# Context attention with a clamp: scores, clips and maxima of 16 heads taken in halves of eight

## The diff under test

In the clamped layer the scores for the maximum are made in two halves of eight heads, both into banks 2 and 3. Half 0 of sample `s + 2` and half 1 of the turned scores of sample `s + 1` are made in slot `s`. The clips of the second half come first and stand between the two maxima, and the exponentials follow that order. The layer without a clip keeps its order.

```diff
-        s_ps, mx = k.sig("scores_made", NT, NI), k.sig("max_found", 2 * NT, NI)
+        s_ps, mx = k.sig("scores_made", 2 * NT if clip else NT, NI), k.sig("max_found", 2 * NT, NI)
...
-        plain = k.sig("plain_scores_made", NT, NI) if clip else None
+        plain = k.sig("plain_scores_made", 2 * NT, NI) if clip else None
...
+                def half_scores(s, half, g):
+
+                    e, t = divmod(s, TG)
+                    if half == 0 and t == 0:
+                        pe.wait_ge(masked.sem, masked.upto(e + 1, g))
+                        pe.wait_ge(k_in.sem, k_in.upto(e + 1, g))
+                    pe.wait_ge(mx.sem, mx.upto(2 * s + half, g))
+                    for j in range(4):
+                        for rg in (2 * half, 2 * half + 1):
+                            rows = slice(32 * rg, 32 * rg + 32)
+                            mm = pe.matmul(k.ps[:, SS + 2 + rg % 2, j * nk:(j + 1) * nk],
+                                           qm[rows, e % 2, j, t * P:(t + 1) * P],
+                                           k_sb[rows, e % 2, t * nk:(t + 1) * nk], start=True, stop=True)
+                    mm.then_inc(s_ps.sem, 1)
+
+                def half_turned(s, half, g):
+
+                    e, t = divmod(s, TG)
+                    pe.wait_ge(ex.sem, ex.upto(2 * s - half, g))
+                    for rg in (2 * half, 2 * half + 1):
+                        rows = slice(32 * rg, 32 * rg + 32)
+                        mm = pe.matmul(half_bank(rg), k_sb[rows, e % 2, t * nk:(t + 1) * nk],
+                                       qm[rows, e % 2, :, t * P:(t + 1) * P], start=True, stop=True)
+                    mm.then_inc(plain.sem, 1)
+
+                def add_half(s, half, g):
+                    pe.wait_ge(nm_in.sem, nm_in.upto(s + 1, g))
+                    pe.wait_ge(clipped.sem, clipped.upto(2 * s + 2 - half, g))
+                    for rg in (2 * half, 2 * half + 1):
+                        rows = slice(32 * rg, 32 * rg + 32)
+                        mm = pe.matmul(half_bank(rg), ones_b[rows, 0:nk],
+                                       turned[rows, s % 2, :, :].rearrange("p j n -> p (j n)"), start=False, stop=True,
+                                       skip_group_check=True)
+                    mm.then_inc(st_ps.sem, 1)
...
+                def body_by_halves(g, first, last):
+                    for s, e, t, before, after, round_before, round_after in slots(first, last):
+                        if s > 1 or not first:
+                            pe.wait_ge(nm_in.sem, nm_in.upto(s + 1, g))
+                            turn_back(s - 2, g)
+                        half_turned(s, 0, g)
+                        if after:
+                            half_scores(s + 1, 1, g)
+                        add_half(s, 1, g)
+                        if before:
+                            outputs(s - 1, g)
+                        if t == 2 and round_before:
+                            turn_outputs(e - 1, g, round_after)
+                        if after:
+                            half_turned(s + 1, 1, g)
+                            if s + 2 < NT or not last:
+                                half_scores(s + 2, 0, g)
+                        add_half(s, 0, g)
+                        if first and s == 1:
+                            pe.wait_ge(raw_in.sem, raw_in.upto(1))
+                        if after:
+                            turn_max(s + 1, g)
+                        if t == 0 and round_after:
+                            pe.wait_ge(v_in.sem, v_in.upto(e + 1, g))
+                            pe.wait_ge(ready.sem, ready.upto(e + 2, g))
+                            project_q(e + 1, g)
+                        if t == 1 and round_after:
+                            project_k(e + 1, g)
+                        if t == 2 and round_before:
+                            project_out(e - 1, g)
+                        if t == 3 and round_after:
+                            pe.wait_ge(k_in.sem, k_in.upto(e + 2, g))
+                            pe.wait_ge(added.sem, added.upto(e, g))
+                            project_v(e + 1, g)
...
+                if clip:
+                    half_scores(0, 0, 0)
+                    half_scores(0, 1, 0)
+                    half_turned(0, 1, 0)
+                    half_scores(1, 0, 0)
+                    turn_max(0, 0)
+                    groups(pe, body_by_halves)
...
+                        if clip:
+                            exps(s, g, (1,))
...
-                        exps(s, g)
+                        exps(s, g, (0,) if clip else (0, 1))
...
+                def top(s, g, halves=(0, 1)):
                     dve.wait_ge(split.sem, split.upto(s - 1, g))
-                    for half in range(2):
+                    for half in halves:
+                        if clip:
+                            dve.wait_ge(s_ps.sem, s_ps.upto(2 * s + half + 1, g))
+                        elif half == 0:
+                            dve.wait_ge(s_ps.sem, s_ps.upto(s + 1, g))
+                        at = SS + (2 if clip else 2 * half)
                         dve.tensor_reduce(negmax[:, s % 2, 8 * half:8 * half + 8].rearrange("p (a h) -> p a h", a=2),
-                                          k.ps[:, SS + 2 * half:SS + 2 * half + 2, 0:4 * nk]
+                                          k.ps[:, at:at + 2, 0:4 * nk]
                                           .rearrange("p a (h n) -> p a h n", n=nk), X, ALU.max,
                                           negate=True).then_inc(mx.sem, 1)
...
+                    if clip and 1 in halves:
                         m = negmax[:, s % 2, :]
                         dve.wait_ge(mx.sem, mx.upto(2 * s + 2, g))
                         dve.tensor_scalar(m, m, clip, -clip, ALU.min, ALU.max).then_inc(top_in.sem, 1)
...
-                def clip_scores(s, g):
-                    for half in range(2):
-                        at = (SS, TT)[half]
-                        both = k.ps[0:nk, at:at + 2, :].rearrange("p a n -> p (a n)")
-                        dve.wait_ge(plain.sem, plain.upto(s + 1, g))
-                        dve.tensor_scalar(both, both, clip, -clip, ALU.min, ALU.max).then_inc(clipped.sem, 1)
+                def clip_scores(s, half, g):
+                    at = (SS, TT)[half]
+                    both = k.ps[0:nk, at:at + 2, :].rearrange("p a n -> p (a n)")
+                    dve.wait_ge(plain.sem, plain.upto(2 * s + 2 - half, g))
+                    dve.tensor_scalar(both, both, clip, -clip, ALU.min, ALU.max).then_inc(clipped.sem, 1)
...
+                def body_by_halves(g, first, last):
+                    for s, e, t, before, after, round_before, round_after in slots(first, last):
+                        if after:
+                            top(s + 1, g, (0,))
+                        clip_scores(s, 1, g)
+                        if t == 3 and round_before:
+                            add(e - 1, g, group_before(e, g), (0, 1))
+                        if after:
+                            top(s + 1, g, (1,))
+                        clip_scores(s, 0, g)
+                        if s > 1 or not first:
+                            scale_outputs(s - 2, g)
+                        if t == 3 and round_before:
+                            add(e - 1, g, group_before(e, g), (2, 3))
+                        if after:
+                            take_max(s + 1, g)
```

More of the change, by code:

```diff
@@ L652, in scores_turned @@
                     pe.wait_ge(ex.sem, ex.upto(2 * s, g))
-                    if not clip:
-                        pe.wait_ge(nm_in.sem, nm_in.upto(s + 1, g))
+                    pe.wait_ge(nm_in.sem, nm_in.upto(s + 1, g))
                     for rg in range(4):
@@ L657, in scores_turned @@
                         mm = pe.matmul(half_bank(rg), k_sb[rows, e % 2, t * nk:(t + 1) * nk],
-                                       qm[rows, e % 2, :, t * P:(t + 1) * P], start=True, stop=bool(clip))
-                    if clip:
-                        mm.then_inc(plain.sem, 1)
+                                       qm[rows, e % 2, :, t * P:(t + 1) * P], start=True, stop=False)
                 def add_max(s, g):
                     for rg in range(4):
-                        if clip and rg % 2 == 0:
-                            pe.wait_ge(nm_in.sem, nm_in.upto(s + 1, g))
-                            pe.wait_ge(clipped.sem, clipped.upto(2 * s + rg // 2 + 1, g))
                         rows = slice(32 * rg, 32 * rg + 32)
                         mm = pe.matmul(half_bank(rg), ones_b[rows, 0:nk],
-                                       turned[rows, s % 2, :, :].rearrange("p j n -> p (j n)"), start=False, stop=True,
-                                       skip_group_check=bool(clip))
+                                       turned[rows, s % 2, :, :].rearrange("p j n -> p (j n)"), start=False, stop=True)
                         if rg % 2:
@@ L726, in body @@
                         scores_turned(s, g, after)
```

(33 more changed lines are left out.)

## What the kernel has to compute

```python
def _L0_xattn_ref(query, key_value, Wq, bq, Wk, bk, Wv, bv, Wo, bo):
    ...
    q = (query @ Wq + bq).reshape(B, Nq, H, D).transpose(0, 2, 1, 3)
    k = (key_value @ Wk + bk).reshape(B, Nkv, H, D).transpose(0, 2, 1, 3)
    v = (key_value @ Wv + bv).reshape(B, Nkv, H, D).transpose(0, 2, 1, 3)
    attn = jnp.einsum('bhqd,bhkd->bhqk', q, k) * scale
    attn = jnp.clip(attn, -CLAMP, CLAMP)
    attn = jax.nn.softmax(attn, axis=-1)
    ...
    x = jnp.einsum('bhqk,bhkd->bqhd', attn, v).reshape(B, Nq, Cq)
    return x @ Wo + bo
...
    x = x + jnp.tanh(g_xattn[0]) * _L0_xattn_ref(_layernorm(x, axis=-1), ctx_768, ...)
```

## Where the time went without the edit

| what | value |
|---|---|
| median of 3 runs | 7363.01 us (7348.23 to 7371.53) |
| the profiled execution's own time | 7370.52 us |
| its span in the profile | 7368.7 us |
| mean granted clock of TensorE | 0.923 |
| TensorE matmul (PE) busy | 6331.6 us, 86% |
| VectorE (DVE) busy | 5302.1 us, 72% |
| ScalarE (ACT) busy | 3678.9 us, 50% |
| GpSimd (POOL) busy | 1935.5 us, 26% |
| clips of the scores (L851), 128 in all | 162.1 to 642.0 us from the span's start |

### Its profile

The page is one execution under the profiler, slowest core; times in us unless marked ns, Lnnn a source line. Parts: engine busy times, 40 slices in busy tenths (PEclk is TensorE's granted clock), DMA queues, the critical chain, the costliest instruction groups (busy, mean ns, idle before and its releaser), DMA issues. The chain is left out here.

```text
span 7368.7 us, 183755 instructions
## 1 busy us (share of the span) xinstructions
PE 6331.6 (86%) x72812; PEld 4305.9 (58%) x72812; DVE 5302.1 (72%) x12921; ACT 3678.9 (50%) x7765; POOL 1935.5 (26%) x3818
## 2 busy tenths in 40 slices
PE   2886799999999999998576969999996989999691
PEld 1544466666666666665444745677774767777471
DVE  7786677777777777776998568677777768777642
ACT  1333355555555555555454442566663456666320
POOL 1220233333333333332233300000002651000147
PEclk8897899999999999999677889999997999999796
DMA  1000000000000000000000100000002310000232
GB/s 43 2 2 2 19 2 2 2 2 2 2 3 2 2 2 2 2 2 2 4 1 1 52 16 2 1 1 1 1 1 81 81 44 12 1 2 1 77 95 82
DMA packets 93428, 121.43 MB, mean 16 GB/s; under 512 B 16642, under 2 KB 62211, under 8 KB 92259
## 3 DMA queue, kind: packets, MB, share of 16 engines
q1 hardware_dynamic: 75330, 74.60, 3.2%
q0 software_dynamic: 17280, 35.42, 2.1%
HBM read 71.31 MB, written 38.80 MB: 15 GB/s over the span
## 5 line engine op out<-in xcount | busy, mean ns | idle before, releaser
L837 DVE TENSOR_REDUCE ga_max<-ps 128x8 f32<-128x1024 f32 (+1 forms) x1152 | 1348.2, 1212 | 266.7 <-PE ps L635 250.1
L780 ACT ACTIVATE nx_all<-ps 128x1024 f32<-128x1024 f32 (+1 forms) x1152 | 1123.8, 1021 | 609.2 <-PE ps L668 603.1
L856 DVE TENSOR_TENSOR ga_turned<-ps,cols 128x512 bf16<-128x512 bf16 x576 | 398.3, 691 | 555.5 <-PE ps L642 555.5
L635 PE MATMUL ps<-ga_k,nx_all 32*128 32x128 f32 (+1 forms) x18432 | 692.2, 287 | 23.2 <-issue 22.2
L657 PE MATMUL ps<-nx_all,ga_k 32*128 32x512 f32 (+1 forms) x4608 | 664.9, 647 | 3.0 <-DVE ga_max L837 3.0
L562 POOL TENSOR_TENSOR nx_all<-ga_q,cols 128x512 f32<-128x512 f32 x576 | 587.3, 1041 | 293.8 <-ACT ga_q L787 293.8
L774 ACT COPY ga_raw<-ps 128x256 f32<-128x256 f32 x576 | 214.6, 373 | 888.6 <-PE ps L697 884.4
L635 PEld LDWEIGHTS ps<-ga_k,nx_all 32*128 32x128 f32 x18432 | 585.2, 190 | 115.3 <-issue 68.4
L689 PE MATMUL ps<-nx_all,ga_v 128*18 128x128 f32 (+1 forms) x18432 | 633.8, 279 | 5.2 <-ACT nx_all L780 5.2
L1211 DVE TENSOR_REDUCE wa_sums<-wa_p 128x4 f32<-128x480 f32 x512 | 332.5, 649 | 349.8 <-ACT wa_p L1153 349.2
L579 POOL TENSOR_TENSOR ga_parts<-ga_max,ones 128x16 bf16<-128x16 f32 x576 | 128.1, 222 | 1663.6 <-DVE ga_max L837 1383.1
(11 more groups left out here) (488 smaller groups left out, 12881.5 us busy)
## 6 DMA issues: line engine op xcount, KB each, us to landing
answered_in_order<-nx_all SPq DMA_DIRECT2D x39, 256.0 KB, 2.0
cv_h<-conv_rows SPq DMA_DIRECT2D x8, 1024.0 KB, 5.9
kept_rows<-nx_all SPq DMA_DIRECT2D x2, 4096.0 KB, 17.3
answered<-nx_all SPq DMA_DIRECT2D x32, 256.0 KB, 2.1
answered_early<-nx_all SPq DMA_DIRECT2D x28, 256.0 KB, 2.5
wa_w<-in_a_w SPq DMA_DIRECT2D x2, 2048.0 KB, 8.1
nxT_all<-in_m_w SPq DMA_DIRECT2D x2, 2048.0 KB, 18.9
out<-x_all SPq DMA_DIRECT2D x8, 512.0 KB, 3.2
```

The source lines that it names most:

```text
L635: mm = pe.matmul(k.ps[:, SS + rg, j * nk:(j + 1) * nk], qm[rows, e % 2, j, t * P:(t + 1) * P], k_sb[rows, e % 2, t * nk:(t + 1) * nk], sta ...
L780: act.activation(pT[0:nk, s % 2, 8 * half:8 * half + 8, :].rearrange("p h n -> p (h n)"), k.ps[0:nk, at:at + 2, :].rearrange("p a n -> p ( ...
L837: dve.tensor_reduce(negmax[:, s % 2, 8 * half:8 * half + 8].rearrange("p (a h) -> p a h", a=2), k.ps[:, SS + 2 * half:SS + 2 * half + 2, 0 ...
L856: dve.tensor_tensor(turned[:, s % 2, :, :], bc(k.ps[:, SO, 256:320].bitcast(BF).unsqueeze(1), [P, 4, P]), bc(k.cols[:, 8:12].unsqueeze(2), ...
```

## Timing with the edit

The kernel needs nearly the same time, 0.48% less.

The changed kernel takes 7329.81 us (median, 7329.23 to 7332.66) against 7363.01 us before: the ratio is 0.9952, with a 95% interval of 0.994 to 0.9963. It is faster by about 33 us. (One of 19 executions of the kernel before in the later comparison took 18752.97 us, with a mean granted clock of 0.483, and is left out of every ratio.) The profiled execution's span went from 7368.7 to 7327.7 us, by 41.0 us.

A forecast was written before the change was run, and what follows sets the result against it. The prediction took VectorE, busy 374.6 of 470 us, as the engine to beat in the context attention. A gain of 0.1 us in each of 64 slots, 6 us, gave 7357 us, between 7315 and 7397 us.

The forecast's parts named there:

- The two waits would mostly go: Context attention: VectorE's waits for scores before the maximum (33.0 us) and turned scores before the clip (28.0 us) mostly go.
- the wait for the turned maximum stayed: Context attention: VectorE's 26.1 us wait stays, since the turned maximum still stands behind the second clip and its addition.
- Each pair, a turned half beside a scores half, would overlap and take about 1.3 us: TensorE, context attention: halves on two of four row groups each run side by side, about 1.3 us a pair.
- The rival: Context attention: halves do not overlap, pairs take 2 us, 0.6 us a slot, 7400 us; slower by over 0.3%: chance 0.27.
- An undisturbed slot would close at 6.85 us against 6.8: Context attention: a slot without longer waits takes some 6.85 us from scores to scores, against 6.8 us before.
- what follows is as long as before: Slot after the second pair, ending near 5.2 us: adding maxima, turning and copying the next ones keep their length.
- Slots in which one of these waits was longer would gain 0.2 us or so, and all slots 0.1 us on average: Context attention: slots with a longer scores or turned-scores wait gain 0.2 us or so; overall 0.1 us a slot, 6 us.
- Slow stretches of the clock would hit a slot that now hangs more on TensorE: Context attention: TensorE, busy 393 of 470 us at mean clock 0.90, makes slow stretches hit the slot; no size given.
- The change would act only in the context attention: Whole kernel: the change acts only in the context attention's 64 slots, one for each sample.

## Review

### Why the prediction was right in direction and range, and wrong in its terms

The prediction was 7357 us, 6 us under the kernel before, in a range of 7315 to 7397 us. Measured: 7329.81 us, 33 us faster. The range held it by luck: the gain of the new order and that of the clock were both missed, by 22 to 25 and by some 30 us in the change's favour, and a loss of 26.5 us in another layer was missed too. With only the two lines that cause this loss put back, the kernel took 7296.42 us, 19 us below the range.

**The main cause.** The experts began 65.6 us earlier in the trace, and 63.1 us of this lie in the clamped layer, between its first and its last copy of the turned maxima (479.1 us before, 416.0 after); of the rest, the layer's start takes 2.9 us more and its end 5.4 us less. The 63.1 us have two parts of nearly one size. One is the new order: VectorE no longer waits for scores before the first maximum or for turned scores before a clip. The other is TensorE's clock: its granted clock in the layer rose from 0.90 to 1.00. A kernel with the old order and one overwritten matmul of 320 columns ahead of each projection, which fills the first of TensorE's two waits in a slot, kept the clock at 1.00 and needed 448.4 us. So 30.7 us are what the clock gives, net of the filler's own cost, and the other 32.4 us are what separates the two orders at full clock, some 4 us of filler among them. The new order itself keeps the clock up; which part of it does so was not tried apart. Against all this stand 26.5 us lost in the layer of the experts.

**The two waits would mostly go: right.** VectorE's waits for the scores and for the turned scores were 61 us together in 470 us; after, they came to 8.5 us in 390 us, and the wait for the turned maximum stayed, 20.2 us, as was said.

**Each pair, a turned half beside a scores half, would overlap and take about 1.3 us: right for the second pair of a slot.** It takes 1.17 us, where its halves take 1.12 and 1.15 us when they run nearly apart. The first pair takes 1.79 us, as its scores half waits for the first maximum. With the scores half moved out of the second pair, behind the turn of the maxima, the kernel took 7373.0 us, 43 us more: the gain of the order hangs on these scores being made there. The rival, 0.6 us a slot slower because halves don't overlap, had no part.

**An undisturbed slot would close at 6.85 us against 6.8: wrong.** It closes at 6.46 us. The second pair was placed well (it starts about 4.0 us into the slot and ends at 5.1), and it does end after the second clip, by 0.16 us. The step that failed is "what follows is as long as before". That stretch of the old slot held the 0.43 us for which VectorE waited for the next scores, the very wait that had just been counted as gone. These are the clips and the next maximum of the old slot (start us, us, engine, line, operation, and the idle time before it with its releaser):

```profile
408.85 2.37 DVE L851 TENSOR_SCALAR ps<-ps 120x1024 f32<-120x1024 f32 x2
413.21 2.22 DVE L837 TENSOR_REDUCE ga_max<-ps 128x8 f32<-128x960 f32 x2 [0.43 <-PE ps L635]
```

From the end of the second clip to the next maximum it was 413.21 - 411.22 = 1.99 us before; in the changed kernel the second clip ends at 407.74 us and the next maximum starts at 409.22, 1.48 us later. The gain of a wait that is taken away has to be taken from the chain too, not only from the list of waits.

**Slots in which one of these waits was longer would gain 0.2 us or so, and all slots 0.1 us on average: wrong, with the step before 22 to 25 us too little.** The other two slots of an undisturbed round went from 7.24 and 7.17 us to 6.56 us each. VectorE's 0.44 us before the clips of the third is gone, and the two additions of the fourth now stand where VectorE would wait. A round of four slots fell from 28.0 to 26.0 us, so by my estimate the order alone is worth about 31 us over 16 rounds, or 0.5 us a slot; the 32.4 us between the filled kernel and the changed one, less the filler's 4, give 28 us.

**Slow stretches of the clock would hit a slot that now hangs more on TensorE: wrong, and the largest term.** The clock was taken as a burden that stays. In the trace before, it fell where TensorE had just waited: at 417 to 419 us TensorE was busy for 1.26 of 2 us, and for the next 3 us the granted clock was 0.53, half of 2.4 GHz for nearly all of it, with TensorE busy throughout; 26 of the layer's 63 slots took over 8 us, mostly 8.5 instead of 7.2. Not every such wait did it: in the two slots ahead, with waits of 0.39 and 0.70 or 0.71 us, the clock stayed at 1.00. That the idle time matters is shown by the matmul that fills the first of the two waits of a slot, with which the clock stayed up. The Trainium skill, "TensorE: Matmul & The Clock Gate", section "HAM oscillation — how this bites in real kernels", describes a loop that waits for a DMA in every turn, is throttled again by it and pays the price in every turn, and another kernel whose clock goes back and forth because TensorE is idle very briefly, but often, between groups of matmuls. This trace agrees with the second: each single wait was 0.45 or 0.71 us, and slow slots came in 13 of 16 rounds. A wait of TensorE that seemed free, since VectorE paced the slot, cost about 1.3 us in the slot behind it.

**The change would act only in the context attention: wrong, by 26.5 us.** In the rewritten `top` the wait for the scores stands behind the wait for the split of the maxima, and so also in the 512 slots of the unclamped layer. VectorE's idle time before the maximum grew from 0.50 to 0.57 us. Three of four slots became 0.07 us longer, from 4.98, 5.59 and 4.92 us to 5.05, 5.66 and 4.99 us, and the fourth stayed at 5.40 us: 128 x 0.21 = 26.9 us. With only these two waits swapped in the kernel before, it took 7390.24 us, ratio 1.0032 (1.0016 to 1.0048); with only these two put back in the changed kernel, 7296.42 us, ratio to the kernel before 0.9907 (0.9886 to 0.9928), and the layer was back at 2672.5 us. The diff showed the swap, and it was not priced. The clock has no part in it: from 820 to 3380 us it was 1.00 in every one of these traces. Why it costs 0.07 us when the wait that ends last comes second is not shown by any run. The Trainium skill, "Perfetto Trace Analysis", section "Identifying Dependency Chains", says that an instruction waiting on several engines may get separate semaphore instructions ahead of it for the further conditions. No row of these traces shows them.

### What to carry to other kernels

Price the idle time of TensorE by the clock behind it as well: look in the windows view for stretches in which the granted clock is near 0.5 right after a wait, and test with a matmul whose result is overwritten before giving such time up as free. When a wait is counted as removed, cut it out of the chain that closes the loop too. And read a diff of shared code for every caller: here two swapped wait lines took back 26.5 of 65.6 us, and the wait that is released last should come first where two stand before an instruction of a tight loop on VectorE, as the two runs with them swapped and put back show for this kernel.

### What was not expected of the hardware

- Two waits on VectorE cost 0.07 us more in one order than in the other, in three of every four slots (0.57 against 0.50 us of idle time before the maximum, 2700 against 2673 us for 512 slots), in two pairs of kernels.
- More work made the kernel before faster: 64 slots with an extra matmul of 0.8 us took 448.4 us instead of 479.1 us, since the granted clock stayed at 1.00.
- The clock fell in one schedule although the records had TensorE busy for 4.62 of the 5 us before (0.66 in the 5 us behind them), while it stayed at 1.00 in the filled kernel at 377.81 of 430 us. The clock also stayed at 1.00 in slots of the kernel before in which TensorE was busy for 0.88 of 2 us. The busy share doesn't rank the schedules.
